# Batch-norm scale, shift and mask as TensorE products in the last phase of a graph kernel

## The chip, the cores and the metric

The kernel runs on one core of one Trainium2 chip. The metric is the device time of one execution in microseconds, the median of the runs shown. The granted TensorE clock is given as a share of 2.4 GHz, so 0.50 is 1.2 GHz.

## What is computed

Four graph layers act on `x` (8 graphs, 2048 nodes, 64 channels) with a 2048 x 2048 adjacency per graph, each followed by a residual and a layer norm. The change touches the end of the fourth:

```python
y = jnp.matmul(adj_matrix, x) + x
y = jnp.matmul(y, weight) + bias
y = y / jnp.maximum(norm, 1e-12)                 # norm of each node's 64 channels
m = mask[..., None]; cnt = jnp.sum(mask)
mean = jnp.sum(y * m, axis=(0, 1)) / cnt         # over all graphs and nodes
var = jnp.sum((y - mean) ** 2 * m, axis=(0, 1)) / cnt
y = ((y - mean) / jnp.sqrt(var + BN_EPS) * gamma + beta) * m
return jax.nn.relu(y)
# then x = layernorm(x + that)
```

Mean and variance run over all eight graphs, so nothing behind them can start before the last graph is through.

## The kernel before

A graph's activations lie as 128 partitions x 16 node tiles x 64 channels (`NC_` = 1024 columns of fp32). Each engine runs a program of its own, written out by hand in order; semaphores tie them. One hardware loop goes over the graphs; in it layers 3 (of the graph before) and 0, 1, 2 are interleaved. For each graph, `stats(b)` on POOL (L1385) multiplies the normalised `y` with the mask into `sq` and subtracts the graph's mean, ACT squares it (L812), DVE sums over tiles (`y_sums`, L1110; `y_squares`, L1119 and L1122). ACT stores `y` to `y_all` in HBM (`y_store`, L820), since SBUF is full of the transposed adjacency `at`; `x` goes to `x3_all`. SP loads the next data into `y` only when that store has landed.

Behind the loop comes the last phase. PE ends the last aggregation (L523) and projects (L448). `y_norm` normalises the last graph, `y_store` stores it, and SP waits for this store and for `at_used` before it reloads all eight `y` (L396) and `x` (L398) into the space of `at`. Meanwhile DVE combines the graphs' statistics in a chain of small instructions (L1237 to L1270); PE helps with two products against a matrix of ones that sum over partitions and broadcast (L710 and L712). The last link gives `scale` and `shift`, one value per channel.

Then eight graphs are normalised in a software pipeline over three engines:

- DVE `z_scale` (L1280): y times scale.
- POOL L1428 adds shift, L1430 multiplies with the mask.
- DVE `z_residual`: relu and residual in one instruction (L1288), sum over channels (L1291), mean (L1293).
- POOL L1436 subtracts the mean; ACT squares (L914).
- DVE `z_deviation`: sum (L1299), scaling (L1301), reciprocal (L1303); ACT takes the root (L923); DVE `z_finish`: three small steps (L1309 to L1313) and the product with the inverse deviation (L1315).
- SP stores the graph (L401).

DVE's order is: residual of b, scale of b+2, deviation of b-1, finish of b-2.

## Time and profile before

| | before |
|---|---|
| median of three runs | 2464.05 us (2462.31 to 2469.86) |
| profiled execution | 2473.12 us |
| its span, first to last instruction | 2471.3 us |
| PE / DVE / ACT / POOL busy over the span | 88% / 53% / 38% / 25% |
| mean granted clock | 0.966 |

The page divides the span into 40 slices; the clock reads 9 tenths in all but the last two, where it reads 5, and there PE is at 1 and 0 tenths. These two slices and a part of the one ahead are the last phase. Times in a timeline are in microseconds from the first instruction. A row's length includes what the instruction waits for inside its engine; "idle before" is what its engine stood still ahead of it, and who released it.

### The profile page before, as it was taken

What the parts mean: (1) busy time and instruction counts of PE and PEld (TensorE: products, weight loads), DVE (VectorE), ACT (ScalarE), POOL (GpSimd) and SP (SyncE); (2) the same over time, 40 slices, a digit from 0 to 9 for tenths busy, and PEclk for the clock granted to TensorE, in tenths of its full rate; (3) what the DMA queues carried; (4) which work ended last, traced back from release to release, by engine and by line L of the source; (5) the groups of instructions that cost most, each with busy time, mean ns of one, the idle gap of its engine ahead of it and who ended that gap; (6) DMA issues with size and microseconds to landing.
All of it is one profiled execution on the core that took longest, in us unless ns stands there. A gap on an engine that the chain in (4) does not pass through costs nothing.

```text
span 2471.3 us, 41602 instructions
## 1 busy us (share of the span) xinstructions
PE 2170.7 (88%) x12788; PEld 990.4 (40%) x12788; DVE 1299.2 (53%) x2629; ACT 946.7 (38%) x1959; POOL 607.9 (25%) x596
## 2 busy tenths in 40 slices
PE   4889899998999989998999989999899989999810
PEld 2345344443445334443444434453344534454300
DVE  6940188313972169511893139721695118921179
ACT  5830177102751057410771127510573117710111
POOL 2410044101440024200441014400242004410055
PEclk9999999999999999999999999999999999999955
DMA  8920688017951389216880179513891168801431
GB/s 225 322 87 18 250 276 275 26 52 286 303 177 43 138 279 305 79 43 245 268 287 27 51 290 300 177 43 148 280 308 64 43 249 277 274 26 51 179 144 68
DMA packets 336873, 431.58 MB, mean 175 GB/s; under 512 B 17138, under 2 KB 280308, under 8 KB 321268
## 3 DMA queue, kind: packets, MB, share of 16 engines
q1 hardware_dynamic: 334048, 420.31, 51.0%
q10 hardware_dynamic: 2708, 9.44, 1.2%
q8 instruction: 106, 1.74, 0.3%
q14 instruction: 11, 0.09, 0.0%
HBM read 417.11 MB, written 12.58 MB: 174 GB/s over the span
## 4 chain that ended last, share of the span: by engine, by line
PE 71%; DMA 11%; DVE 8%; issue 6%; ACT 2%; POOL 1%; SPq 0%; ACTq 0%; DVEq 0%; POOLq 0%
PE acc L523 13%; PE side L415 9%; PE acc L478 9%; PE acc L479 9%; PE acc L480 9%; PE acc L426 8%; DMA pair<-adj 7%; PE acc L543 5%; DMA col_ring<-adj 4%; PE side L418 3%; PE side L468 2%; DVE at L940 1%; PE side L448 1%; ACT gate L726 1%; PE side L433 1%
## 5 line engine op out<-in xcount | busy, mean ns | idle before, releaser
L1339 POOL TENSOR_TENSOR pair<-pair,gate 128x512 f32<-128x512 f32 x256 | 326.0, 1273 | 672.4 <-DVE pair L939 644.7
L415 PE MATMUL side<-ident,col_ring 128*128 128x128 f32 x2048 | 339.8, 289 | 101.5 <-DVE at L940 35.4
L523 PE MATMUL acc<-at,xs 128*64 128x512 f16 x3072 | 392.0, 395 | 26.4 <-DVE xs L1048 23.4
L478 PE MATMUL acc<-at,pair 128*128 128x512 f16 (+1 forms) x1024 | 388.5, 379 | 0.0
L480 PE MATMUL acc<-at,pair 128*128 128x512 f16 (+1 forms) x1024 | 388.1, 379 | 0.0
L479 PE MATMUL acc<-at,pair 128*128 128x512 f16 (+1 forms) x1024 | 388.1, 379 | 0.0
L723 ACT ACTIVATE at<-side 128x512 f32 (+1 forms) x512 | 305.9, 598 | 202.0 <-PE side L415 170.1
L415 PEld LDWEIGHTS side<-ident,col_ring 128*128 128x128 f32 x2048 | 218.6, 142 | 393.2 <-issue 204.1
L940 DVE TENSOR_TENSOR at<-side,at 128x512 f32 (+1 forms) x512 | 349.3, 682 | 0.0
L726 ACT ACTIVATE gate<-side 128x512 f32<-128x512 f32 x512 | 305.0, 596 | 0.1
L426 PE MATMUL acc<-pair,v 128*64 128x512 f32 x1024 | 273.1, 617 | 6.1 <-POOL v L1352 6.1
L523 PEld LDWEIGHTS acc<-at,xs 128*64 128x64 f16 x3072 | 159.7, 112 | 225.0 <-issue 88.5
L801 ACT ACTIVATE ht<-acc 128x512 f32<-128x512 f32 x64 | 38.2, 597 | 524.6 <-PE acc L480 524.6
L1088 DVE TENSOR_TENSOR rows<-side,bias 128x512 f32<-128x512 f32 x64 | 44.0, 688 | 368.2 <-PE side L468 368.2
L1376 POOL TENSOR_TENSOR xs<-x,cbias 128x1024 f32<-128x1024 f32 x8 | 18.8, 2350 | 766.9 <-DVE x L1036 766.9
L939 DVE TENSOR_TENSOR pair<-row_ring,side 128x512 f32<-128x512 f32 x256 | 175.3, 685 | 54.4 <-ACT at L723 40.0
L418 PE MATMUL side<-ur,ul 128*128 128x512 bf16 x512 | 197.5, 386 | 0.0
L991 DVE TENSOR_TENSOR rows<-side,mask 128x512 f32<-128x512 f32 x16 | 11.1, 691 | 340.1 <-PE side L433 340.1
L939 DVE TENSOR_TENSOR pair<-ht,side 128x512 f32<-128x512 f32 x256 | 175.2, 684 | 18.6 <-ACT at L723 14.4
L945 DVE SCALAR_TENSOR_TENSOR pair<-pair,gate 128x512 f32<-128x512 f32 x256 | 174.6, 682 | 0.0
L732 ACT ACTIVATE pair<-pair 128x512 f32<-128x512 f32 x256 | 162.1, 633 | 4.0 <-POOL pair L1339 4.0
L478 PEld LDWEIGHTS acc<-at,pair 128*128 128x128 f16 (+1 forms) x1024 | 101.0, 99 | 139.3 <-issue 28.8
(154 smaller groups left out, 2046.0 us busy)
## 6 DMA issues: line engine op xcount, KB each, us to landing
col_ring<-adj SPq DMA_DIRECT2D x512, 256.0 KB, 5.1
row_ring<-adj SPq DMA_DIRECT2D x128, 512.0 KB, 5.7
ht<-adj SPq DMA_DIRECT2D x128, 512.0 KB, 5.6
pair<-adj SPq DMA_DIRECT2D x56, 1024.0 KB, 6.8
row_ring<-adj SPq DMA_DIRECT2D x32, 1024.0 KB, 4.9
col_ring<-adj SPq DMA_DIRECT2D x32, 1024.0 KB, 7.0
y<-x_in SPq DMA_DIRECT2D x8, 512.0 KB, 4.3
xs<-adj SPq DMA_DIRECT2D x8, 512.0 KB, 3.8
```

Of the source, the lines that this page charges most:

```text
L415: mm = nc.tensor.transpose(turn[:, q % 2, t * P:(t + 1) * P], col_ring[:, q, t, :], ident[:, :])
L418: nc.tensor.matmul(uu[:, q % 2, :], ul[:, bass.ds(i * P, P)], ur[:, q * W:(q + 1) * W], start=True, stop=True).then_inc(uu_done[q], 1)
L426: mm = nc.tensor.matmul(acc[g * C:(g + 1) * C, q, :], v[:, s, :], k_slot[:, s, c:c + W], start=first, stop=last)
L478: nc.tensor.matmul(out_c, hi, at_q(0, j, c), start=start, stop=False)
L479: nc.tensor.matmul(out_c, hi, at_q(1, j, c), start=False, stop=False)
L480: return nc.tensor.matmul(out_c, lo, at_q(0, j, c), start=False, stop=stop)
L523: mm = nc.tensor.matmul(acc[g * C:(g + 1) * C, home, :], xs[:, i, part_ * C:(part_ + 1) * C], at[:, h, i, c:c + W], start=(first and n == ...
L723: nc.scalar.activation(at_q(0, i, q), turn[:, q % 2, :], ACT.Copy).then_inc(at_hi[q], 1)
L726: nc.scalar.activation(gate[:, q % 2, :], uu[:, q % 2, :], ACT.Sigmoid).then_inc(gated[q], 1)
L939: nc.vector.tensor_tensor(k, row_slot(s)[:, q * W:(q + 1) * W], turn[:, q % 2, :], ALU.add).then_inc(row_used[q], 1)
L940: nc.vector.tensor_tensor(at_q(1, i, q), turn[:, q % 2, :], at_q(0, i, q), ALU.subtract)\
L1339: nc.gpsimd.tensor_tensor(k, k, gate[:, 0, :], ALU.mult).then_inc(k_done[q], 1)
```

## The change

y stays masked: POOL multiplies `y` itself with the mask behind the statistics (`y_kept`), and the store waits for that. The last graph's `y` isn't stored and reloaded. SP loads seven `y` as soon as `at` is free.

PE then turns each `y` by eight 128 x 128 transposes into the PSUM tile `side`, ACT copies it to `yt` (channels of two node tiles on the partitions). With these as stationary operands and a diagonal matrix `scale_d` as moving one, eight products per graph give y times scale per node in PSUM; two products more, of the turned mask (16 rows) and `shift_t`, add shift times mask. So z comes out of PSUM, and DVE reads it there in `z_residual`. `fill` products, 3 ahead of each turn and 10, 30 and 20 around the two sum products, write a bank that nobody reads. Centring goes from POOL to ACT: sixteen `Identity` activations per graph, each of 64 columns with the negative mean of its tile as bias. Root and Newton steps are replaced by one power on POOL. The working tiles are kept per graph, and DVE's order becomes: residual of b+2, deviation of b, finish of b-1.

```diff
--- before.py
+++ after.py
@@ -62,7 +62,7 @@
             return [sem(f"{name}{i}") for i in range(n)]
-        y_all = nc.dram_tensor("y_all", (B, P, NC_), F32).ap()
+        y_all = nc.dram_tensor("y_all", (B - 1, P, NC_), F32).ap()
         x3_all = nc.dram_tensor("x3_all", (B, P, NC_), F32).ap()
@@ -189,27 +189,28 @@
...
+        Z_MEAN, Z_VAR, Z_RSTD = [9 * C + k * B * T for k in range(3)]
+        yf = at[:, 0, 0:8, :].rearrange("p a n -> p (a n)").bitcast(F32)
+        xf = at[:, 0, 8:16, :].rearrange("p a n -> p (a n)").bitcast(F32)
+        yt = at[:, 1, 0:8, :].rearrange("p a n -> p (a n)").bitcast(F32)
+        work = at[:, 1, 8:10, :].rearrange("p a n -> p (a n)").bitcast(F32)
+        mask_t = at[0:T, 1, 10, :].bitcast(F32)
+        shift_t = at[0:T, 1, 11, :].bitcast(F32)
+        scale_d = at[:, 1, 12, 0:2 * P].bitcast(F32)
+        def graph(ap, b):
+            return ap[:, b * NC_:(b + 1) * NC_]
+        def graph_tiles(ap, b):
+            return graph(ap, b).rearrange("p (t c) -> p t c", c=C)
+        def z_column(k, b, t=0, n=T):
+            return ht[:, k + b * T + t:k + b * T + t + n]
+        def z_bank(b, h):
+            return acc[:, b % 2 * KP + h, :]
@@ -387,12 +409,10 @@
                         sp.wait_ge(l2_used, b * T + L2_BEFORE[i] + 1 + OPEN_L2)
                     l2_load(b, i)
...
-            sp.wait_ge(y_out, 16 * (B + 2))
+            sp.wait_ge(y_out, 16 * (B + 1))
             sp.wait_ge(x3_out, 16 * (B + 1))
             sp.wait_ge(at_used, B * T + T)
-            for b in range(B):
+            for b in range(B - 1):
                 sp.dma_start(yf[:, b * NC_:(b + 1) * NC_], y_all[b]).then_inc(fy_in[b], 16)
             for b in range(B):
                 sp.dma_start(xf[:, b * NC_:(b + 1) * NC_], x3_all[b]).then_inc(fx_in[b], 16)
...
+            def turn_y(b):
+                if b < B - 1:
+                    pe.wait_ge(fy_in[b], 16)
+                else:
+                    pe.wait_ge(y_kept, B)
+                if b >= 2:
+                    pe.wait_ge(y_t_made, b - 1)
+                src = graph(yf, b) if b < B - 1 else y
+                for k in range(HALF):
+                    h, a = divmod(k, TQ)
+                    mm = nc.tensor.transpose(side[:, b % 2, h, a * P:(a + 1) * P], src[:, k * P:(k + 1) * P], ident[:, :])
+                mm.then_inc(y_turned, 1)
+            def affine(b):
+                pe.wait_ge(y_t_made, b + 1)
+                if b >= 2:
+                    pe.wait_ge(z_step, 2 * (b - 2) + 1)
+                for h in range(2):
+                    nc.tensor.matmul(z_bank(b, h), mask_t[:, b * P:(b + 1) * P], shift_t[:, h * W:(h + 1) * W],
+                                     start=True, stop=False)
+                    for k in range(TQ):
+                        a = b * NC_ + h * W + k * P
+                        mm = nc.tensor.matmul(z_bank(b, h)[:, k * P:(k + 1) * P], yt[:, a:a + P], scale_d,
+                                              start=False, stop=(k == TQ - 1))
+                mm.then_inc(z_mm, 1)
+            pe.wait_ge(evac, evacs(B - 1, 3, KP))
+            for b in range(B):
+                h, a = divmod(b, TQ)
+                mm = nc.tensor.transpose(acc[0:T, h, a * P:(a + 1) * P], mask[:, b * T:(b + 1) * T], ident[:, :])
+            mm.then_inc(mask_turned, 1)
+            turn_y(0)
+            pe.wait_ge(y_bias, B * 2 + OPEN)
+            for b in range(1, B - 1):
+                fill(Q - 1, 3, xs[:, 0:TQ, :].rearrange("p t c -> p (t c)"))
+                turn_y(b)
+            pe.wait_ge(mask_t_made, 1)
             pe.wait_ge(const_made, 2)
             pe.wait_ge(sums_ready, 1)
             nc.tensor.matmul(acc[:, 0, 0:C + 1], all_ones[:, :], ht[:, 0:C + 1], start=True, stop=True).then_inc(sums_mm, 1)
+            fill(Q - 1, 10, xs[:, 0:TQ, :].rearrange("p t c -> p (t c)"))
+            turn_y(B - 1)
+            fill(Q - 1, 30, xs[:, 0:TQ, :].rearrange("p t c -> p (t c)"))
             pe.wait_ge(sums_ready, 2)
             nc.tensor.matmul(acc[:, 1, 0:C], all_ones[:, :], ht[:, 2 * C:3 * C], start=True, stop=True).then_inc(sums_mm, 1)
+            fill(Q - 1, 20, xs[:, 0:TQ, :].rearrange("p t c -> p (t c)"))
+            pe.wait_ge(z_weights, 2)
+            for b in range(B):
+                affine(b)
         @block.scalar
@@ -819,7 +884,7 @@
             def y_store(b):
-                act.wait_ge(y_done, b * 2 + 2)
+                act.wait_ge(y_kept, b + 1)
                 act.dma_start(y_all[bass.ds(b, 1), :, :].rearrange("a p n -> p (a n)"), y[:, :]).then_inc(y_out, 16)
             def layers_0_to_2(b, with_stats=False):
@@ -877,7 +942,6 @@
                 for c in range(KP):
                     evacuate(b, 3, c)
                 y_norm(b)
-                y_store(b)
             start_at_one(act, *gated)
             act.sem_inc(x3_out, 16)
...
+            def y_transposed(b):
+                act.wait_ge(y_turned, b + 1)
+                nc.scalar.activation(graph(yt, b), side[:, b % 2, :, :].rearrange("p h w -> p (h w)"), ACT.Copy)\
+                  .then_inc(y_t_made, 1)
+            act.wait_ge(at_used, B * T + T)
+            act.wait_ge(mask_turned, 1)
+            nc.scalar.activation(mask_t, acc[0:T, 0:KP, :].rearrange("p h w -> p (h w)"), ACT.Copy).then_inc(mask_t_made, 1)
+            for b in range(B - 1):
+                y_transposed(b)
             stats(B - 1)
-            xf = at[:, 0, 8:16, :].rearrange("p a n -> p (a n)").bitcast(F32)
-            sqf = at[:, 1, 0:8, :].rearrange("p a n -> p (a n)").bitcast(F32)
+            y_transposed(B - 1)
             act.wait_ge(var_inverse, 1)
             nc.scalar.activation(ht[:, 4 * C:5 * C], ht[:, 3 * C:4 * C], ACT.Sqrt).then_inc(var_root, 1)
             def z_squares(b):
+                act.wait_ge(z_mean, b + 1)
+                for t in range(T):
+                    xt = graph_tiles(xf, b)[:, t, :]
+                    ins = nc.scalar.activation(xt, xt, ACT.Identity, bias=z_column(Z_MEAN, b, t, 1))
+                ins.then_inc(z_centred, 1)
                 act.wait_ge(z_centred, b + 1)
-                nc.scalar.activation(sqf[:, b * NC_:(b + 1) * NC_], xf[:, b * NC_:(b + 1) * NC_], ACT.Square)\
-                  .then_inc(z_sq, 1)
-            z_squares(0)
+                nc.scalar.activation(graph(yt, b), graph(xf, b), ACT.Square).then_inc(z_sq, 1)
             for b in range(B):
-                if b + 1 < B:
-                    z_squares(b + 1)
-                act.wait_ge(z_inverse, b + 1)
-                w = b % 2 * T
-                nc.scalar.activation(ht[:, ROOT + w:ROOT + w + T], ht[:, INVERSE + w:INVERSE + w + T], ACT.Sqrt)\
-                  .then_inc(z_root, 1)
+                z_squares(b)
         @block.vector
...
-            nc.vector.tensor_tensor(shift, cbias[:, 4, :], shift, ALU.subtract).then_inc(shift_ready, 1)
...
-            def z_scale(b):
-                dve.wait_ge(fy_in[b], 16)
-                nc.vector.tensor_tensor(graph_tiles(yf, b), graph_tiles(yf, b), over_tiles(scale, T, C), ALU.mult)\
-                  .then_inc(z_scaled, 1)
+            link(nc.vector.tensor_tensor(shift, cbias[:, 4, :], shift, ALU.subtract))
+            nc.vector.tensor_tensor(scale_d.rearrange("p (t c) -> p t c", c=C), ident[:, :].rearrange("p (t c) -> p t c", c=C),
+                                    over_tiles(scale, 2, C), ALU.mult).then_inc(z_weights, 1)
+            nc.vector.tensor_tensor(shift_t.rearrange("p (t c) -> p t c", c=C),
+                                    ident[0:T, 0:T].unsqueeze(2).broadcast_to([T, T, C]),
+                                    shift[0:T, :].unsqueeze(1).broadcast_to([T, T, C]), ALU.mult)\
+              .then_inc(z_weights, 1)
...
+                dve.wait_ge(z_mm, b + 1)
+                nc.vector.scalar_tensor_tensor(graph(xf, b), acc[:, b % 2 * KP:b % 2 * KP + KP, :].rearrange("p h w -> p (h w)"),
+                                               0.0, graph(xf, b), ALU.max, ALU.add).then_inc(z_step, 1)
...
+                nc.vector.tensor_tensor(graph_tiles(xf, b), graph_tiles(xf, b),
+                                        z_column(Z_RSTD, b).unsqueeze(2).broadcast_to([P, T, C]), ALU.mult)\
                   .then_inc(z_out, 1)
-            z_scale(0)
-            z_scale(1)
-            for b in range(B + 2):
+            for b in range(2):
+                z_residual(b)
+            for b in range(B + 1):
+                if b + 2 < B:
+                    z_residual(b + 2)
                 if b < B:
-                    z_residual(b)
-                if b + 2 < B:
-                    z_scale(b + 2)
-                if 1 <= b <= B:
-                    z_deviation(b - 1)
-                if b >= 2:
-                    z_finish(b - 2)
+                    z_deviation(b)
+                if b >= 1:
+                    z_finish(b - 1)
         @block.gpsimd
@@ -1388,6 +1440,7 @@
                 nc.gpsimd.tensor_tensor(sq_tiles, y_tiles, spread_mask(b), ALU.mult).then_inc(y_masked, 1)
                 pool.wait_ge(y_shift, b + 1)
                 nc.gpsimd.tensor_tensor(sq_tiles, y_tiles, over_tiles(y_mean, T, C), ALU.add).then_inc(y_diff, 1)
+                nc.gpsimd.tensor_tensor(y_tiles, y_tiles, spread_mask(b), ALU.mult).then_inc(y_kept, 1)
             def y_norm(b):
...
-            pool.wait_ge(shift_ready, 1)
-            for b in range(B + 1):
-                if b < B:
-                    z = yf[:, b * NC_:(b + 1) * NC_].rearrange("p (t c) -> p t c", c=C)
-                    pool.wait_ge(z_scaled, b + 1)
-                    nc.gpsimd.tensor_tensor(z, z, over_tiles(ht[:, 7 * C:8 * C], T, C), ALU.add).then_inc(z_shifted, 1)
-                    pool.wait_ge(z_shifted, b + 1)
-                    nc.gpsimd.tensor_tensor(z, z, spread_mask(b), ALU.mult).then_inc(z_masked, 1)
-                if b >= 1:
-                    r = xf[:, (b - 1) * NC_:b * NC_].rearrange("p (t c) -> p t c", c=C)
-                    m = ht[:, MEANS + (b - 1) % 2 * T:MEANS + ((b - 1) % 2 + 1) * T]
-                    pool.wait_ge(z_mean, b)
-                    nc.gpsimd.tensor_tensor(r, r, m.unsqueeze(2).broadcast_to([P, T, C]), ALU.add).then_inc(z_centred, 1)
+            for b in range(B):
+                pool.wait_ge(z_var, 2 * b + 2)
+                nc.gpsimd.tensor_tensor(z_column(Z_RSTD, b), z_column(Z_VAR, b), half_neg[:, 0:1].broadcast_to([P, T]), ALU.pow)\
+                  .then_inc(z_rstd, 1)
 # ---- launch: one core; the host only arranges the arrays ----
```

## Rows read from the trace of the kernel before

**Rows 1.** By stretch: length; PE, PEld, DVE, ACT, POOL busy (count); clock; DMA share; GB/s.

```profile
2362.60:2380.60 18.00, 1.35 (x4) 1.01 (x4) 16.21 (x25) 2.60 (x3) 2.34 (x1) 0.50 0.95 373
2380.60:2467.90 87.30, 0.00 (x0) 0.00 (x0) 81.07 (x89) 9.40 (x16) 59.11 (x24) 0.50 0.15 60
```

**Rows 2.** Groups by line, 2380.6 to 2471.3: shapes, count, busy us, mean ns, idle.

```profile
L1288 DVE SCALAR_TENSOR_TENSOR at<-at 128x1024 f32<-128x1024 f32 x8 | 16.7, 2083 | 4.3 <-POOL at L1430 4.3
```

**Rows 3.** Timeline of the last graphs: start us, length us, engine, line, operation, tiles.

```profile
2455.86 1.22 DVE L1288 SCALAR_TENSOR_TENSOR at<-at 128x1024 f32<-128x1024 f32 x1
2457.11 1.22 DVE L1291 TENSOR_REDUCE ht<-at 128x16 f32<-128x1024 f32 x1
...
2458.45 1.21 DVE L1299 TENSOR_REDUCE ht<-at 128x16 f32<-128x1024 f32 x1
...
2466.65 1.23 DVE L1315 SCALAR_TENSOR_TENSOR at<-at,ht 128x1024 f32<-128x1024 f32 x1
```

**Rows 4.** Timeline from the last aggregation to the statistics' end.

```profile
2340.36 10.53 PE L523 MATMUL acc<-at,xs 128*64 128x512 f16 x96
...
2351.58 2.00 PE L448 MATMUL acc<-l3ws,rows 64*128 64x64 f32 x32 [0.69 <-ACT rows L793]
...
2364.18 2.34 POOL L1390 TENSOR_TENSOR gate<-y,v 128x1024 f32<-128x1024 f32 x1 [2.24 <-DVE v L1112]
...
2365.15 1.92 DVE L1240 TENSOR_TENSOR at<-y_sum,over 128x512 f32<-128x512 f32 x1
...
2367.11 0.69 DVE L1241 TENSOR_TENSOR at<-at,count 128x512 f32<-128x512 f32 x1
...
2368.56 0.17 DVE L1246 RECIPROCAL ht<-acc 128x1 f32<-128x1 f32 x1
...
2376.94 0.69 PE L712 MATMUL acc<-ht,w2s 128*128 128x64 f32 x2 [10.90 <-DVE ht L1256]
...
2380.49 0.23 DVE L1270 TENSOR_TENSOR ht<-cbias,ht 128x64 f32<-128x64 f32 x1
```

**Rows 5.** Timeline of one graph's statistics in the main loop: POOL, ACT's queue, DVE.

```profile
1052.06 2.35 POOL L1390 TENSOR_TENSOR gate<-y,v 128x1024 f32<-128x1024 f32 x1 [23.28 <-DVE v L1112]
...
1062.15 0.34 ACTq L823 DMA_DIRECT2D y_all<-y  x1
...
1073.27 0.69 DVE L1088 TENSOR_TENSOR rows<-side,bias 128x512 f32<-128x512 f32 x1 [21.29 <-PE side L468]
```

**Rows 6.** Timeline of TensorE: fp32 products and transposes at full and half pace.

```profile
27.70 1.09 PE L415 MATMUL side<-ident,col_ring 128*128 128x128 f32 x4 [0.55 <-DVE at L940]
...
899.84 0.66 PE L415 MATMUL side<-ident,col_ring 128*128 128x128 f32 x4
...
1033.44 2.05 PE L468 MATMUL side<-w1s,ht 128*128 128x128 f32 x16
...
1150.12 1.94 PE L543 MATMUL acc<-col_ring,x 128*64 128x512 f32 x8 [0.55 <-DMA col_ring<-adj]
```

**Rows 7.** ScalarE: two activations in a row (timeline), one of 64, eight of 1024 columns (groups).

```profile
1030.87 1.08 ACT L801 ACTIVATE ht<-side 128x512 f32<-128x512 f32 x2 [3.08 <-PE side L457]
...
L914 ACT ACTIVATE at<-at 128x1024 f32<-128x1024 f32 x8 | 8.5, 1057 | 73.7 <-POOL at L1436 73.7
...
L910 ACT ACTIVATE ht<-ht 128x64 f32<-128x64 f32 x1 | 0.3, 256 | 9.7 <-DVE ht L1260 9.7
```

**Rows 8.** GpSimd's power (groups and timeline), and a VectorE product beside it.

```profile
L1348 POOL TENSOR_TENSOR d<-deg,half_neg 128x1 f32 x112 | 61.9, 552 | 0.0
...
2355.99 3.25 POOL L1397 TENSOR_TENSOR rstd<-rstd,half_neg 128x8 f32<-128x8 f32 x2 [56.86 <-DVE rstd L1181]
...
2357.67 0.69 DVE L1184 TENSOR_TENSOR y<-y,rstd 128x512 f32<-128x512 f32 x1 [0.97 <-POOL rstd L1397]
```

**Rows 9.** Busy time by stretch with the granted TensorE clock (columns as in rows 1).

```profile
40.00:42.00 2.00, 1.21 (x5) 0.85 (x5) 1.41 (x4) 1.08 (x3) 0.00 (x0) 0.57 1.03 320
...
1150.00:1155.00 5.00, 3.01 (x14) 0.97 (x16) 0.00 (x0) 0.00 (x0) 0.00 (x0) 1.00 1.02 424
```

More of the change, by code:

```diff
@@ L191, in build @@
         y_done = sem("y_done")
+        y_kept = sem("y_kept")
         y_out = sem("y_out")
         x3_out = sem("x3_out")
-        fy_in = sems("fy_in", B)
+        fy_in = sems("fy_in", B - 1)
         fx_in = sems("fx_in", B)
@@ L200, in build @@
         var_root = sem("var_root")
-        shift_ready = sem("shift_ready")
-        z_scaled = sem("z_scaled")
-        z_shifted = sem("z_shifted")
-        z_masked = sem("z_masked")
+        mask_turned = sem("mask_turned")
+        mask_t_made = sem("mask_t_made")
+        y_turned = sem("y_turned")
+        y_t_made = sem("y_t_made")
+        z_weights = sem("z_weights")
+        z_mm = sem("z_mm")
         z_step = sem("z_step")
@@ L209, in build @@
         z_var = sem("z_var")
-        z_inverse = sem("z_inverse")
-        z_root = sem("z_root")
-        z_newton = sem("z_newton")
+        z_rstd = sem("z_rstd")
         z_out = sem("z_out")
@@ L292, in build @@
         U_STEPS = W0_STEP + 3 * 4 + 3
-        MEANS, INVERSE, ROOT, NEWTON = [9 * C + k * 2 * T for k in range(4)]
+        Z_MEAN, Z_VAR, Z_RSTD = [9 * C + k * B * T for k in range(3)]
[14 more added lines that the diff above has]
+            return acc[:, b % 2 * KP + h, :]
         OPEN = 1
@@ L564, in add_x, with fill @@
                                              xs[:, t, part_ * C:(part_ + 1) * C], ident16[:, :], start=False, stop=False)
-            def fill(home, count):
+            def fill(home, count, src=at[:, 0, 0, 0:W]):
                 for n in range(count):
-                    nc.tensor.matmul(acc[:, home, :], ident16[:, :], at[:, 0, 0, 0:W], start=True, stop=True)
+                    nc.tensor.matmul(acc[:, home, :], ident16[:, :], src, start=True, stop=True)
             def layer_3(b):
@@ L1213, in _ @@
             y_sums(B - 1)
-            yf = at[:, 0, 0:8, :].rearrange("p a n -> p (a n)").bitcast(F32)
-            xf = at[:, 0, 8:16, :].rearrange("p a n -> p (a n)").bitcast(F32)
-            sqf = at[:, 1, 0:8, :].rearrange("p a n -> p (a n)").bitcast(F32)
-            work = at[:, 1, 8:10, :].rearrange("p a n -> p (a n)").bitcast(F32)
             step = [0]
@@ L1269, in _ @@
             link(nc.vector.tensor_tensor(shift, mu, scale, ALU.mult))
[L1270 to L1281 removed]
+            link(nc.vector.tensor_tensor(shift, cbias[:, 4, :], shift, ALU.subtract))
[5 more added lines that the diff above has]
+              .then_inc(z_weights, 1)
             def z_residual(b):
[L1285 removed]
+                m = z_column(Z_MEAN, b)
                 dve.wait_ge(fx_in[b], 16)
[L1287 to L1289 removed]
+                dve.wait_ge(z_mm, b + 1)
+                nc.vector.scalar_tensor_tensor(graph(xf, b), acc[:, b % 2 * KP:b % 2 * KP + KP, :].rearrange("p h w -> p (h w)"),
+                                               0.0, graph(xf, b), ALU.max, ALU.add).then_inc(z_step, 1)
                 dve.wait_ge(z_step, 2 * b + 1)
@@ L1295, in z_deviation @@
             def z_deviation(b):
-                r = ht[:, INVERSE + b % 2 * T:INVERSE + (b % 2 + 1) * T]
+                var = z_column(Z_VAR, b)
                 dve.wait_ge(z_sq, b + 1)
-                nc.vector.tensor_reduce(r, graph_tiles(sqf, b), AX.X, ALU.add).then_inc(z_var, 1)
+                nc.vector.tensor_reduce(var, graph_tiles(yt, b), AX.X, ALU.add).then_inc(z_var, 1)
                 dve.wait_ge(z_var, 2 * b + 1)
-                nc.vector.tensor_scalar(r, r, 1.0 / C, LN_EPS, ALU.mult, ALU.add).then_inc(z_var, 1)
@@ L1302, in z_deviation @@
-                dve.wait_ge(z_var, 2 * b + 2)
-                nc.vector.reciprocal(r, r).then_inc(z_inverse, 1)
+                nc.vector.tensor_scalar(var, var, 1.0 / C, LN_EPS, ALU.mult, ALU.add).then_inc(z_var, 1)
             def z_finish(b):
-                w = b % 2 * T
-                r, root, newton = [ht[:, k + w:k + w + T] for k in (INVERSE, ROOT, NEWTON)]
-                dve.wait_ge(z_root, b + 1)
-                nc.vector.reciprocal(newton, root).then_inc(z_newton, 1)
-                dve.wait_ge(z_newton, 3 * b + 1)
@@ L1311, in z_finish @@
-                nc.vector.tensor_tensor(newton, newton, r, ALU.mult).then_inc(z_newton, 1)
-                dve.wait_ge(z_newton, 3 * b + 2)
-                nc.vector.tensor_tensor(root, root, newton, ALU.add).then_inc(z_newton, 1)
-                dve.wait_ge(z_newton, 3 * b + 3)
-                nc.vector.scalar_tensor_tensor(graph_tiles(xf, b), graph_tiles(xf, b), 0.5,
-                                               root.unsqueeze(2).broadcast_to([P, T, C]), ALU.mult, ALU.mult)\
-                  .then_inc(z_out, 1)
@@ L1319, in _ @@
[L1319 to L1329 removed]
+                dve.wait_ge(z_rstd, b + 1)
+                nc.vector.tensor_tensor(graph_tiles(xf, b), graph_tiles(xf, b),
+                                        z_column(Z_RSTD, b).unsqueeze(2).broadcast_to([P, T, C]), ALU.mult)\
+                  .then_inc(z_out, 1)
```

12 lines of the change are left out of this document (removed).

## The prediction

> **What bounds the kernel now.** I first read the busy times of the stretches at the end [rows 1]. From 2362.6 to 2380.6 us DVE walks through the statistics, busy 16.21 of 18.00 us. From 2380.6 to 2467.9 comes the normalisation of all eight graphs: 87.3 us with DVE busy 81.07, POOL 59.11, ACT 9.40 and PE idle at granted clock 0.50. So the 105 us of the statistics and the normalisation are what the change can reach, and in 87 of them only DVE and POOL matter.
>
> Next I read what these 81 us are. The lines of that stretch give L1288 a mean of 2083 ns [rows 2]; the last pass alone, when POOL has little left, shows the same line at 1.22 us, the reduces at 1.22 and 1.21, and the last product of a graph at 1.23 [rows 3]. The difference is a wait inside the instruction: while POOL ran L1390 (2364.18 to 2366.52), DVE's L1240 took 1.92 us, its neighbour L1241 of the same shape 0.69 [rows 4]. A DVE instruction with two inputs in SBUF starts when POOL's is over. The bound of the phase is thus DVE stretched by POOL's 24 instructions of 2.46 us on average.
>
> **What the change takes from DVE and POOL.** In the final loop DVE loses L1280 (1024 columns, some 1.2 us per graph), two reciprocals, the Newton steps and all its waits for POOL; POOL loses three large instructions per graph and gets one small power. From start to start, the rows leave per graph: residual 1.25 (2455.86 to 2457.11), mean with its scaling 1.34 (to 2458.45), deviation 1.21 and its scaling some 0.1, product 1.25 [rows 3]. That is 5.15 us, 41 us for eight. Taking z from PSUM instead of SBUF I cost at nothing: DVE then has one SBUF input less.
>
> **Before the final loop.** (a) POOL's new product with the mask, 1024 columns, costs 1.9 to 2.34 us, by its neighbour L1390 [rows 4]; the last one follows L1390 at 2366.5, just where DVE has three two-input instructions in a row, so I charge it whole: 1.9 us on DVE's chain (bounds 0 and 2.3). In graphs 0 to 6 it is free: POOL's product would end about 2 us after 1052.06 + 2.35 = 1054.4, and ACT issues that graph's store at 1062.15; DVE's next instruction starts at 1073.27, after 21.29 us of idle time [rows 5]. If that cover went, it would cost up to 2 us on SP's reload of y, seven times. (b) DVE gets `scale_d` (128 columns, about 0.3 us) and `shift_t` (1024 columns, 1.2 us like the reduce in [rows 3]), plus a link: 1.5 us. It ended L1270 at 2380.72 [rows 4]; the weights are ready at 2380.72 + 1.9 + 1.5 = 2384.1.
>
> (c) SP no longer waits for the last store. PE is done with `at` at 2350.9 [rows 4], and there the 15 loads now start; at the 373 GB/s of [rows 1] their 7.9 MB take 21 us, in the shade of the statistics, and the seven of y, first in line, 10. SP has nothing else queued then. (d) PE's new queue has to stay ahead of DVE. Eight transposes take 1.0 to 1.2 us at full clock (four in 0.66) and 1.6 at half (four in 1.09) [rows 6]. A fill is one f16 product of 512 columns: 96 of them, two side by side, take 10.53 us [rows 4], so 0.22 each. PE ends the projection at 2351.58 + 2.00 = 2353.6 [rows 4]; mask transposes 1.0, first turn 1.1, six rounds of 3 fills and a turn at 0.65 + 1.02: it reaches the first sum product at 2365.7. DVE wants its result at L1246, 2368.56 + 1.9 = 2370.5 [rows 4]: 4.7 us of cover. Then 10 fills (2.2), the turn of graph 7 once masked at about 2369 (1.1), 30 fills (6.5): 2376.7, against sums that are ready at 2376.94 + 1.9 = 2378.8. Then 20 fills, 4.3 us, against DVE's 5.3 us from L712 to the weights. By this PE delays nothing, by one or two us each time. (e) ACT takes over one mask evacuation and eight of y, about 1.0 us each; seven stand ahead of its `Square` for the statistics. PE's last of them comes at 2365.7, so the Square ends at about 2368, needed at 2373.9. Cover 5 us.
>
> **PE in the final loop.** One 128x128 fp32 product is two records of which sixteen take 2.05 us, 0.118 each; eight products 1.9 us. The two rank-16 products with 512 moving columns are two records each; eight such records, again two side by side, last 1.94 us, so four steps of under 0.49; with the drain of the last one off, about 0.45 a record and 1.8 us for the four. Together 3.7 us per graph [rows 6], under DVE's 5.15 if the clock is full. The first graph is exposed: 2384.1 + 3.7 + 0.2 = 2388.0, DVE's start.
>
> **ACT in the final loop.** It now centres as well: 16 pieces of 64 columns with a bias per partition, and the Square of 1.06 that it has already. No row shows such a bias. A single 64-column activation takes 0.26 us, and two in a row overlap by 0.11 (two of 0.597 in 1.08); the Square is in [rows 7] too. So a piece is 0.15 from below; from above I take 0.37, one overlap dearer than the single one. I choose 0.26, because it is the nearest row and the unknown operand can only add to 0.15. Per graph 16 x 0.26 + 1.06 + 0.1 for two handovers = 5.3 us: ACT becomes the tight engine, level with DVE. The Trainium skill (ScalarE: Activation LUTs, What ACT_TABLE_LOAD costs) gives an activation with a pointer bias 280 ns + 0.833 ns per column, less 93 ns in a row: an estimate of 0.24 a piece, by which the sum would end 2 to 3 us earlier; no row here shows it.
>
> **POOL in the final loop.** The power of 1 column takes 0.55 us, two of 8 columns 3.25 [rows 8]. By the straight line 16 columns take 2.9 us. It fits into a graph's 5.3, and DVE's product L1184 kept its 0.69 us beside one [rows 8], so it does not stretch DVE. It stands in the way only once, for the last graph.
>
> **The sum.** DVE has the first mean 2.6 us after 2388.0; ACT needs 8 x 5.3 = 42.4, and 0.3 for means that come late; then the last deviation 1.3, power and handover 3.0, product 1.25: 2438.9. Behind the last product there were 2471.3 - 2467.9 = 3.4 us for store and end [rows 3]. Span 2442.3 instead of 2471.3, 29.0 less. The profiled execution took 2473.1 us, 9 more than the median 2464.05, so I take the difference over: 2435.0. Pieces of 0.15 make DVE the bound and give 5.7 us more; no collision in (a) 1.9 more: 2427. Pieces of 0.37 cost 8 x 1.7 = 14 us: 2449.
>
> **The rivals.** (1) *The clock falls while PE turns y.* PE's work is then transposes and few fills. For it: in layer 0's first stripes, also transposes and few products, the clock read 0.57 at 40 to 42 us with PE busy 1.21 of 2.00. Against it: at 1150 to 1155, busy 3.01 of 5.00, it stood at 1.00 [rows 9]. Price: a round costs 1.28 + 1.64 = 2.9 us, the first sum product comes at 2375, 4.9 after DVE wants it, and the 30 fills then end 3.5 us late: 8 us, 2443. Beside this stands the Trainium skill (TensorE: Matmul & The Clock Gate, Part 4), by which transpose-mode work does not bring the full clock; the layer-0 rows with transposes at full pace [rows 6] do not separate it, since other products lie between.
>
> (2) *The bias makes pieces dear, 0.37 us.* ACT bounds at 7.0 us per graph, 2449 as above.
>
> (3) *The fills do nothing*: clock 0.50 throughout, as now [rows 1]. Turns delay the first sum to 2375, 30 fills take 12.8 us and put the second at 2395, twenty more end at 2403, and an affine takes 7.2 us (both rows doubled), above DVE's 5.15. 2403 + 58 + 13.6 for the last graph's steps + 3.4 = 2478: 6.7 us later than the old span, 2471. Against it: with PE busy only 3.01 of 5.00 us in [rows 9] the clock stood at 1.00, and here it would be busy all the time.
>
> (4) *Slower: ACT's centring.* The span is 2399.5 + 8A, A being ACT's time per graph; it passes the old one at A = 9.0, pieces of 0.49 us, and is 0.3% over at 0.55. At 0.60, more than twice the nearest row, A = 10.7, span 2485, median 2478. Nothing in the rows shows a piece that long; the bias operand is merely unseen.
>
> **How the numbers follow.** A measurement of this kernel tells about 0.3% (7.4 us) from no change. Forecast 2435 (bounds 2427 to 2441): 0.60. Rival 1, 2443: 0.17. Rival 2, 2449: 0.12. Rival 3, 2471: 0.06, within 0.3%. Rival 4, 2478: 0.05. Faster 0.89, same 0.06, slower 0.05. The range takes in forecast, rivals 1 and 2 and a run's own scatter of some 3 us: 2424 to 2452.
>
> **What would show it.** Right: the stretch from the weights to the last product lasts about 55 us instead of 87; DVE's residual stays near 1.22 us; PEclk is 1.0 behind 2354; PE waits for DVE before both sum products and never the reverse; ACT is busy nearly without a gap in the loop. Wrong: the profile shows DVE idle behind PE at L1246 or before a residual (clock), or a centring piece far from 0.26 us, or POOL's power beside stretched DVE instructions. The prediction fails altogether if affines at half clock or centring set a period above 9 us. If DVE sets the period instead, its two reduces and two products are the next bound, and the gain is 35 us.

## The result and the profile after

Over ten executions each, the changed kernel takes 2456.1 us (2449.1 to 2462.5) and the kernel before 2472.5 us (2462.3 to 2475.5): a ratio of 0.9936 with the 95% interval 0.9921 to 0.9952. That is 16.4 us less, where 29 were forecast and where the predicted time was 2435 with 2452 as the upper end. The profiled execution took 2449.1 us, its span is 2447.3.

First the busy times of the last phase, in the columns of [rows 1]: up to the first z product, up to the moment at which the granted clock falls, up to the last z product, and to the end of DVE's work.

```profile
2350.80:2380.80 30.00, 26.06 (x154) 15.47 (x152) 24.51 (x36) 12.63 (x14) 9.84 (x5) 1.00 0.62 245
2380.80:2399.00 18.20, 18.12 (x82) 10.38 (x82) 10.01 (x13) 10.88 (x39) 1.01 (x1) 1.00 0.00 0
2399.00:2429.00 30.00, 29.90 (x79) 17.47 (x78) 19.33 (x24) 23.58 (x81) 17.10 (x5) 0.51 0.18 71
2429.00:2443.90 14.90, 0.00 (x0) 0.00 (x0) 11.32 (x13) 4.98 (x17) 9.52 (x3) 0.50 0.26 106
```

Of the last phase, [rows 1] shows 87.3 us of final loop at clock 0.50 with an idle PE. Here PE is at work for 48 us, without a gap, and that is the surprise of these rows: at 2399 us the clock goes from 1.00 to 0.50 though PE had been busy for 18.12 of 18.20 us, and it stays there for 30 us of which PE works 29.90.

The statistics came out as worked out. Timeline, columns as in [rows 3]:

```profile
2362.68 0.39 PE L768 MATMUL acc<-ht,w2s 128*128 128x65 f32 x2
...
2363.78 2.35 POOL L1443 TENSOR_TENSOR y<-y,mask 128x1024 f32<-128x1024 f32 x1
...
2364.40 2.27 DVE L1309 TENSOR_TENSOR at<-at,count 128x512 f32<-128x512 f32 x1
...
2366.71 0.69 DVE L1310 TENSOR_TENSOR at<-y_sum,at 128x512 f32<-128x512 f32 x1
...
2367.43 0.17 DVE L1314 RECIPROCAL ht<-acc 128x1 f32<-128x1 f32 x1
...
2375.85 0.43 PE L773 MATMUL acc<-ht,w2s 128*128 128x64 f32 x2 [2.11 <-DVE ht L1324]
...
2379.61 1.21 DVE L1341 TENSOR_TENSOR at<-ident,ht 16x1024 f32<-16x1024 f32 x1
...
2380.88 1.12 PE L747 MATMUL acc<-at 16*128 16x512 f32 x2 [0.27 <-DVE at L1341]
```

PE had its first sum product done at 2363.1, four microseconds before DVE wanted it at L1314; before the second it waited (2.11 us), and DVE stood still only for the product itself (0.53 us, in the kernel before 0.79). POOL's added product L1443 collides with L1309, the instruction of [rows 4]'s L1241: 2.27 us instead of 0.69. The rest of the chain keeps its lengths, and L1341 ends at 2380.8.

Then the final loop at full and at half clock:

```profile
2381.93 0.97 PEld L751 LDWEIGHTS acc<-at 128*128 128x128 f32 x8 [0.76 <-issue]
...
2383.01 1.12 PE L747 MATMUL acc<-at 16*128 16x512 f32 x2
...
2384.07 1.16 PE L751 MATMUL acc<-at 128*128 128x128 f32 x8
...
2385.33 1.22 DVE L1351 SCALAR_TENSOR_TENSOR at<-acc,at 128x1024 f32<-128x1024 f32 x1 [4.51 <-PE acc L751]
...
2388.05 3.93 ACT L991 ACTIVATE at<-at,ht 128x64 f32<-128x64 f32 x16 [10.56 <-DVE ht L1356]
...
2397.99 2.92 POOL L1476 TENSOR_TENSOR ht<-ht,half_neg 128x16 f32<-128x16 f32 x1 [31.86 <-DVE ht L1364]
...
2398.17 1.22 DVE L1351 SCALAR_TENSOR_TENSOR at<-acc,at 128x1024 f32<-128x1024 f32 x1 [0.26 <-PE acc L751]
...
2402.79 2.08 PE L751 MATMUL acc<-at 128*128 128x128 f32 x8
...
2404.79 2.07 PE L747 MATMUL acc<-at 16*128 16x512 f32 x2
2404.97 1.23 DVE L1351 SCALAR_TENSOR_TENSOR at<-acc,at 128x1024 f32<-128x1024 f32 x1 [1.66 <-PE acc L751]
...
2406.80 2.08 PE L751 MATMUL acc<-at 128*128 128x128 f32 x8
...
2409.07 3.80 POOL L1476 TENSOR_TENSOR ht<-ht,half_neg 128x16 f32<-128x16 f32 x1 [3.01 <-DVE ht L1364]
```

A half of a graph's z products is one pair of `L747` records and eight of `L751`. At full clock halves follow each other every 2.14 us (2380.88, 2383.01), at half clock every 4.0 (2402.79, 2406.80). At half clock DVE's residual L1351 waits 1.7 to 2.9 us for PE in each graph: the eight start at 2385.33, 2389.61, 2393.89, 2398.17, then 2404.97, 2412.99, 2421.00 and 2429.01, the last four 8.0 us apart. The chain of work that ended last runs through PE's z products without a break from 2380.9 to 2428.9: here PE sets the time.

In the tables of the experiments, three stretches divide the last phase. "Statistics" is from DVE's first bias instruction for the last graph (2353.63 before) to its first residual, "loop" from there to the end of the last product, "tail" from there to the end of the span. "Clock" says how long after the first z product the granted clock fell.

| kernel | statistics | loop | tail | clock in the loop |
|---|---|---|---|---|
| before | 33.6 | 80.6 | 3.4 | 0.50 throughout, no z products |
| the prediction | 34.4 | 50.9 | 3.4 | 1.00 |
| changed, first profile | 34.5 | 58.6 | 3.4 | fell after 18.5 us |
| changed, `e1_again` | 35.9 | 64.4 | 3.4 | fell after 12 us |
| changed, `e12_again` | 34.5 | 64.3 | 3.4 | fell after 12 us |
| `e3_dense_moving` | 35.9 | 58.6 | 3.5 | fell after 18 us |
| `e7_masked_in_place` | 33.0 | 67.9 | 3.4 | fell after 8 us |
| `e11_loop_fills` | 35.9 | 51.4 | 3.4 | fell after 18 us, back 3 us later |
| `e10_rows32` | 35.9 | 47.9 | 3.5 | held |
| `e6_rows64` | 34.5 | 47.9 | 3.4 | held |
| `e2_rows128` | 33.9 | 48.7 | 3.4 | held |
| `e9_rows128_timed` | 33.9 | 48.7 | 3.4 | held |
| `e4_no_rank16` | 32.2 | 48.7 | 3.4 | fell after 19 us, back 3 us later |
| `e5_no_fills` | 38.4 | 71.0 | 3.4 | 0.50 from the statistics on |
| `e8_rows128_in_place` | 32.4 | 48.7 | 3.4 | held |

What starts the last phase varies from profile to profile (its bias instruction came at 2347.6 to 2357.9 us), whatever the kernel; that is the main loop's scatter, and it is why the stretches are compared and not the spans.

### The profile page after: what moved, and what is told of

Read it like the earlier page. It is cut to its first block, busy times and chain, and to the rows that moved or that the text cites. A ratio compares the mean times of both kernels' runs of the same rounds, so it can differ in the third digit from the quotient of the medians.

```text
span 2447.3 us, 42218 instructions
## 1 busy us (share of the span) xinstructions
PE 2225.6 (91%) x13000; PEld 1032.7 (42%) x13098; DVE 1261.5 (52%) x2591; ACT 985.2 (40%) x2088; POOL 592.7 (24%) x588
## 4 chain that ended last, share of the span: by engine, by line
PE 72%; DMA 12%; DVE 7%; issue 5%; ACT 2%; POOL 1%; SPq 0%; ACTq 0%; POOLq 0%; DVEq 0%
PE acc L543 13%; PE side L435 9%; PE acc L498 9%; PE acc L500 9%; PE acc L499 9%; PE acc L446 8%; DMA pair<-adj 7%; PE acc L563 5%; DMA col_ring<-adj 4%; PE side L488 2%; PE side L438 2%; PE side L468 1%; DVE at L1013 1%; PE acc L751 1%; ACT gate L791 1%
## 5 line engine op out<-in xcount | busy, mean ns | idle before, releaser
L543 PE MATMUL acc<-at,xs 128*64 128x512 f16 x3072 | 389.2, 393 | 35.5 <-DVE xs L1121 26.7
L543 PEld LDWEIGHTS acc<-at,xs 128*64 128x64 f16 x3072 | 158.6, 112 | 225.3 <-issue 85.3
L438 PE MATMUL side<-ur,ul 128*128 128x512 bf16 x414 | 158.2, 382 | 0.0
```

What stands on the lines that cost most here:

```text
L438: nc.tensor.matmul(uu[:, q % 2, :], ul[:, bass.ds(i * P, P)], ur[:, q * W:(q + 1) * W], start=True, stop=True).then_inc(uu_done[q], 1)
L543: mm = nc.tensor.matmul(acc[g * C:(g + 1) * C, home, :], xs[:, i, part_ * C:(part_ + 1) * C], at[:, h, i, c:c + W], start=(first and n == ...
```

## The experiments

The first question was whether the fall of the clock repeats, and the second which property of the z products it belongs to: the 16 rows of the mask-and-shift products, or their operands, mostly zeros.

**`e1_again`**, the changed kernel unaltered.

> The changed kernel unaltered, for a second look at the moment at which TensorE's clock falls and for its time beside the kernel before on one chip. In the first profile the clock fell at 2399.5 us, 18.6 us after the first z product (2380.9), with TensorE busy without a gap, and a graph's products went from 4.28 to 8.02 us. Theory A (the fall belongs to the kind of work that the z products are): it falls again within the final loop, 10 to 20 us behind its start, and the time is 0.5 to 0.9% under the kernel before. Theory B (a chance event of one execution): no fall within the loop, about 10 us less than the first profile, 1.1% under.

Measured: 2459.9 us, 0.9951 of the kernel before (0.9919 to 0.9982). The clock fell again, after 12 us, and the loop took 64.4. So it is no chance of one execution, but its moment is. There was another, shorter dip ahead of it, from 2379.7 to 2383.1 us, in the fills behind the second sum product; the statistics took 1.3 us more for it.

**`e2_rows128`**: the same two products per graph and half, but with 128 rows, of which 112 are zeros.

```diff
-        mask_t = at[0:T, 1, 10, :].bitcast(F32)
-        shift_t = at[0:T, 1, 11, :].bitcast(F32)
+        mask_t = at[:, 1, 10, :].bitcast(F32)
+        shift_t = at[:, 1, 11, :].bitcast(F32)
...
+            pool.wait_ge(at_used, B * T + T)
+            nc.gpsimd.memset(mask_t, 0.0).then_inc(cleared, 1)
+            nc.gpsimd.memset(shift_t, 0.0).then_inc(cleared, 1)
```

> The rank-16 products get 128 rows instead of 16: turned mask and shift are padded with zero rows, the result is unchanged and so is the number of columns and passes. Theory A1 (the fall comes from products that use few rows of the array): the clock stays at 1.00 through the final loop, which is then some 10 us shorter than in the changed kernel. Theory A2 (from fp32 products with mostly zero operands): it falls as before, since the added rows are zeros and the diagonal operand is still one; the time is that of the changed kernel within 3 us.

Its busy times, from the first z product to the last, and behind it:

```profile
2383.00:2414.00 31.00, 28.71 (x160) 20.60 (x160) 24.89 (x31) 24.18 (x85) 12.43 (x4) 1.00 0.09 36
2414.00:2435.60 21.60, 0.00 (x0) 0.00 (x0) 15.38 (x19) 14.92 (x52) 16.13 (x5) 0.53 0.30 120
```

The clock held at 1.00 until PE had nothing more to do, and the loop took 48.7 us, 10 to 19 less than in the profiles with 16 rows. Theory A1 stands, A2 falls: the operands had more zeros than before. A second effect shows in the timeline:

```profile
2384.92 1.02 PE L748 MATMUL acc<-at 128*128 128x512 f32 x2
...
2385.78 0.86 PEld L752 LDWEIGHTS acc<-at 128*128 128x128 f32 x7 [0.24 <-issue]
...
2386.67 1.02 PE L748 MATMUL acc<-at 128*128 128x512 f32 x2
2386.94 1.23 DVE L1354 SCALAR_TENSOR_TENSOR at<-acc,at 128x1024 f32<-128x1024 f32 x1 [3.93 <-PE acc L752]
...
2390.44 1.23 DVE L1354 SCALAR_TENSOR_TENSOR at<-acc,at 128x1024 f32<-128x1024 f32 x1 [0.82 <-PE acc L752]
```

Halves now follow each other every 1.75 us instead of 2.14. With 16 rows, the weight load of L751 waited 0.76 us behind the mask product (in the rows of after); with 128 rows the first of these loads starts while the mask product runs (2385.35), and it and the next wait 0.24 each.

**`e3_dense_moving`** tested the same pair of theories from the other side.

```diff
-            nc.vector.tensor_tensor(scale_d.rearrange(...), ident[:, :].rearrange(...),
+            nc.vector.tensor_tensor(scale_d.rearrange(...), all_ones[:, :].rearrange(...),
```

> The moving operand of the eight 128x128 products per graph is dense (ones times scale) instead of diagonal, so z is another sum and the output another one; instructions and their shapes are the same. Theory A2 (mostly zero operands let the clock fall): the clock stays at 1.00 and the final loop is some 10 us shorter. Theory A1 (few rows) or any theory of the shapes alone: it falls as in the changed kernel, and the time is the same within 3 us.

```profile
2381.00:2398.00 17.00, 17.00 (x81) 10.08 (x80) 9.78 (x12) 10.68 (x38) 0.81 (x1) 1.00 0.00 0
2399.00:2420.00 21.00, 21.00 (x56) 12.22 (x54) 13.53 (x17) 17.85 (x61) 12.36 (x4) 0.50 0.19 76
```

Same fall, same loop (58.6 us), to the tenth that of the first profile. The zeros of the diagonal operand have no part in it.

**`e4_no_rank16`** left the mask-and-shift products out.

> The two rank-16 products per graph (mask times shift) are left out, so the shift is missing from z. TensorE's work per graph falls from 4.28 to about 2.2 us at full clock and from 8.0 to 4.0 at half, under DVE's 5.15 and ACT's 4.9 either way. If TensorE at half clock is what cost the rest of the gain, the final loop is 11 to 14 us shorter than the changed kernel's even if the clock falls; DVE waits for TensorE only before its first residual. If ACT's centring is the bound (the prediction's sum), it gains only the 2.1 us of the first graph.

Measured: loop 48.7 us and 2436.0 us of span, 11.3 under the first profile. The loop is 9.9 us shorter than in that profile, a little less than the 11 to 14 expected (15.7 shorter than in `e1_again`). DVE waited for PE only at the start. The clock did fall here too, at 2400.5, without any 16-row product, but here PE had been idle between the graphs: it was busy 12.16 of 18.00 us from 2381 to 2399, and had just stood still for 4.01 us. One graph's products ran almost wholly at half clock, 3.65 us instead of 2.02, and DVE did not wait for them. So what costs time is PE's length at half clock where it exceeds the period of the other engines; a whole loop at half clock, 4.0 us per graph against 5.06, was not seen and is an estimate. Without PE in the way, ACT is the next bound: its 4.91 us per graph follow each other without a gap from 2386.6 to 2426.0, and at the end DVE waits for it (1.75 and 2.35 us before the last two deviations).

**`e10_rows32` and `e6_rows64`** took 32 and 64 rows of the same padded tiles.

> 32 rows instead of 16 (clock fell) or 64 (clock held), the rest zero rows. Either outcome narrows the place: if the clock holds, loop 48 us from the first residual to the last product with a step of 4.28 us per graph at its start; if it falls, 58 to 68 us.

> Between the changed kernel (16 rows) and the one with 128: the rank-16 products take 64 rows, 48 of them zero. The steps between a 512-column product and the next 128-column one were 0.78 us per graph shorter with 128 rows, and the clock held until TensorE had no more work. If it is the number of rows that tells for the clock, it either falls later than 18 us after the first z product or holds; if only a product that leaves most of the array idle lets it fall, 64 rows hold it. If 128 rows were needed, it falls as with 16: loop 58 to 64 us from the first residual to the last product, against 48.7 with 128 rows.

Here are the stretches of their z products, first 32 rows, then 64:

```profile
2388.00:2422.00 34.00, 34.00 (x158) 19.52 (x157) 24.91 (x30) 26.02 (x92) 12.38 (x4) 1.00 0.08 32
```

```profile
2380.00:2413.00 33.00, 33.00 (x156) 19.57 (x156) 25.30 (x31) 26.45 (x94) 12.81 (x4) 1.00 0.09 38
```

Both held the clock and both kept halves 2.14 us apart (a loop of 47.9 us). That separates the two effects. Halves at 1.75 us were had only with 128 rows, holding the clock with 32 too, and only the clock matters: at 2.14 us a half, PE is still faster than DVE. PE was busy all the time with 16 rows (18.12 of 18.20 us) as with 32 and 64, so neither the busy share nor the wait of 0.76 us tells the kernels apart; the number of rows does. Each of these two rests on one execution. That their loops are even 0.7 us shorter than that with 128 rows comes from the last graph: POOL's last power took 2.9 us there, and 3.8 in `e2_rows128`, where it met a product of DVE's.

**`e5_no_fills`** left the fills out.

> All unread products are left out; the products of the change stay. Theory F (the fills carry the clock over the statistics, but it falls in the final loop anyway): the clock is at 0.50 from the statistics on, so the first four graphs' products take 8.0 instead of 4.28 us too: about 15 us more than the changed kernel in the final loop, less up to 1 us that the turns then save. Rival 3 of the prediction with its price for the fills themselves (they delay the sums at half clock) does not apply, since there are none. Rival: TensorE is off the path by then and the fills are worth nothing: the same time within 3 us.

Measured: 2468.5 us, 0.9985 of the kernel before (0.9967 to 1.0004), no change that can be told. Clock and products:

```profile
2361.00:2366.00 5.00, 4.28 (x33) 3.34 (x32) 2.68 (x3) 3.60 (x4) 2.32 (x2) 1.00 1.02 418
2366.00:2371.00 5.00, 1.14 (x9) 0.79 (x7) 4.90 (x6) 2.59 (x3) 4.57 (x2) 0.92 1.03 410
2371.00:2376.00 5.00, 1.97 (x8) 1.57 (x8) 4.72 (x9) 2.31 (x2) 0.09 (x1) 0.50 0.70 279
```

```profile
2380.77 0.69 PE L770 MATMUL acc<-ht,w2s 128*128 128x64 f32 x2 [7.66 <-DVE ht L1320]
2386.04 2.07 PE L747 MATMUL acc<-at 16*128 16x512 f32 x2 [4.59 <-DVE at L1337]
```

The turns, transposes alone, ran to 2366.7 with the clock at 1.00 up to 2370; then PE had too little to do. From the first z product on, a half took 4.0 us, and the loop 71.0. The statistics grew by 4 us as well, since the first graph's products took 8.0 instead of 4.3. The expected 15 us more in the loop are 12.4 against the first profile and 6.6 against `e1_again` and `e12_again`, in which the clock fell earlier. In medians the fills are worth 8 to 12 us of a gain of 12 to 16.

**`e11_loop_fills`** kept the 16 rows and put three full-size f16 products behind each graph's z products.

> The changed kernel with its 16-row products, and three unread f16 products of full size behind each graph's z products, 0.65 us at full clock: 4.28 + 0.65 = 4.93 us per graph, still under DVE's 5.06. Theory (the clock falls because the 16-row products are half of TensorE's time and nothing dense stands beside them): the clock holds or falls later, 48 to 52 us from the first residual to the last product. If it falls anyway, the fills only add: 8.0 + 1.3 = 9.3 us per graph at half clock, 65 to 75 us.

```profile
2379.00:2397.00 18.00, 18.00 (x83) 9.79 (x82) 8.86 (x10) 10.76 (x38) 0.00 (x0) 1.00 0.00 0
2397.00:2401.00 4.00, 4.00 (x14) 2.29 (x13) 2.39 (x4) 3.97 (x14) 2.90 (x1) 0.57 0.00 0
2401.00:2421.00 20.00, 19.10 (x92) 10.64 (x90) 18.85 (x24) 18.38 (x67) 13.41 (x4) 1.00 0.21 83
```

The clock fell as late as in the first profile, but for 3 us only, and came back with PE at the same mix of work. Loop 51.4 us, span 2438.2. In the changed kernel it never came back before PE was done.

**`e7_masked_in_place`** removed the collision: POOL masks y itself, the sums are taken over y, and `y_kept` is gone.

```diff
-                nc.gpsimd.tensor_tensor(sq_tiles, y_tiles, spread_mask(b), ALU.mult).then_inc(y_masked, 1)
+                nc.gpsimd.tensor_tensor(y_tiles, y_tiles, spread_mask(b), ALU.mult).then_inc(y_masked, 1)
...
-                nc.gpsimd.tensor_tensor(y_tiles, y_tiles, spread_mask(b), ALU.mult).then_inc(y_kept, 1)
```

> POOL masks y in place before the statistics instead of making a masked copy and masking y again afterwards, so the added POOL product of each graph is gone and with it the collision with DVE behind the last graph. Theory: from the last graph's first bias instruction to the first residual DVE takes 1.6 to 2.1 us less than the 34.5 and 35.9 us of the changed kernel's two profiles. Rival: the collision was hidden and nothing changes there (within 0.5 us). The clock falls in the final loop as in the changed kernel.

```profile
2359.32 1.90 POOL L1439 TENSOR_TENSOR y<-y,mask 128x1024 f32<-128x1024 f32 x1 [0.81 <-DVE y L1256]
...
2364.57 1.91 DVE L1307 TENSOR_TENSOR at<-y_sum,over 128x512 f32<-128x512 f32 x1
...
2366.52 0.69 DVE L1308 TENSOR_TENSOR at<-at,count 128x512 f32<-128x512 f32 x1
```

L1308, in the place of L1309, is back at 0.69 us, and the statistics take 1.6 us less than in the first profile (and 2.9 less than in `e1_again`, whose statistics had the dip of the clock). In this execution the clock fell only 8 us into the loop,

```profile
2385.00:2389.00 4.00, 4.00 (x20) 2.24 (x19) 2.62 (x3) 0.43 (x2) 0.00 (x0) 1.00 0.00 0
2390.00:2395.00 5.00, 5.00 (x15) 3.05 (x15) 2.62 (x3) 4.97 (x19) 0.00 (x0) 0.50 0.00 0
```

so that the loop took 67.9 us and the gain was hidden: the span is 2457.2.

**`e8_rows128_in_place`, `e9_rows128_timed` and `e12_again`** are the timed ones.

> 128-row products together with masking in place: DVE's period of 5.06 us sets the final loop. First residual 32 us after the last graph's first bias instruction, 48.7 us from there to the last product, 3.4 behind: about 2437 in a profile whose last phase starts at 2353, and 34 to 36 us (1.4%) under the kernel before.

> Only the zero rows, timed: turned mask and shift padded to 128 rows, nothing else. If TensorE's half clock is the whole of what the changed kernel lacks, the ratio to the kernel before is 0.988 (29 us under, the gain that was predicted), and the step from the first residual to the last product is 48.7 us in the profile. If the scatter of the changed kernel (2449 to 2468 us) has another source than the moment of the fall, these executions scatter as widely; else they lie within 10 us.

> The changed kernel once more, beside the padded one on the same chip: 0.993 to 0.996 of the kernel before, and in the profile a fall of the clock within the final loop, at a moment that I can't name (it came 18.6, 15 and, in the kernel with masking in place, 7.6 us after the first z product).

| kernel | median | ratio to before | 95% interval |
|---|---|---|---|
| changed (`e12_again`) | 2459.7 | 0.9944 | 0.9920 to 0.9968 |
| 128 rows (`e9_rows128_timed`), same chip | 2440.1 | 0.9869 | 0.9845 to 0.9894 |
| 128 rows and masking in place (`e8_rows128_in_place`) | 2440.0 | 0.9872 | 0.9851 to 0.9892 |

With zero rows the change brings 1.3%, twice what it brought without. Masking in place adds nothing that these intervals show, though its 1.6 us stand in the profile (32.4 against 33.9 us). The 31.4 us that `e8_rows128_in_place` gained are less than the 34 to 36 expected. Nor does the clock rest on the profiled executions alone: its mean over the span was 0.973 to 0.980 in all 21 executions of the changed kernel and 0.982 to 0.987 in all 12 with 128 rows.

On the scatter, the first branch of the expectation of `e9_rows128_timed` came true: its executions lie between 2432.0 and 2446.7, 15 us apart and not within 10, no narrower than the 11 of `e12_again`. The moment of the fall is thus not what scatters the executions most; the ten microseconds of the main loop are the likelier source. (The expectation of `e12_again` gives 15 us for the fall in `e1_again`; the profile shows 12.)

## Why the prediction was wrong

**The step that failed** is "PE in the final loop": 3.7 us per graph, "under DVE's 5.15 if the clock is full", and the condition taken as given. It was put into two rivals, and both had the low clock elsewhere: rival 1 let the clock fall while PE turns y, where it stood at 1.00, and rival 3 let it be low throughout. I argued against rival 3 with PE's busy share, 3.01 of 5.00 us in [rows 9] at clock 1.00. That row says nothing about the z products: those of L543 in it use all 128 rows. A busy share does not say how many rows a product uses, and the runs showed that this counts: products with 16 rows lost the clock within the loop in each of the five profiles that entered it at full clock with no fills between, and with 32, 64 and 128 rows none of five did. At half clock a graph's products take 8.0 us, above DVE's 5.06, and PE sets the loop: 58.6 to 67.9 us instead of 47.9 to 48.7. What I should have seen is that nothing in the trace of before shows a stretch with half of PE's time in 16-row products, so that its clock had to be bounded from both sides like any unseen resource. The price of rival 3's affine, 7.2 us, was somewhat low too: twice 3.7 is 7.4, and it measured 8.0.

**The sizes.** 16-row products cost 4.28 us per graph at full clock, not 3.7: [rows 6] were read from products whose weight loads were not held up. It cost 0.6 us once, for the first graph. From the median of the changed kernel's three profiled loops, 64.3 us, to the 50.9 forecast there are 13.4 us; the padded kernel's 48.7 shows that with the clock held the forecast was right to 2.2 us. Two errors make these up, an ACT period of 4.91 us instead of 5.3 (3.1 us less over eight graphs) and a last power of 3.8 us instead of 2.9 (0.9 more).

**Right, by the same steps.** DVE's intrinsic loop, 5.15 us per graph: 5.06. The weights: 1.5 us for the two added instructions, 1.4 measured (2379.41 to 2380.82). The collision charged at 1.9 us: 1.6 by `e7_masked_in_place`. PE ahead of both sum products, the turns in their cover, the loads of y from 2348.1: as forecast. The statistics took 34.5 us where the sum has 34.4, closer than its terms were: the first graph's products cost 0.6 us more, the collision and the weights 0.4 less. Masking in graphs 0 to 6 at nothing: no experiment separates it, and the main loop's scatter would hide a microsecond.

**ACT.** A centring piece was put at 0.26 us; sixteen take 3.93 and 3.91, so 0.245 each. The Trainium skill's figures (ScalarE: Activation LUTs, What ACT_TABLE_LOAD costs), an estimate of 0.24, were nearer than my nearest row, and the trace agrees with them. Rivals 2 and 4, with dearer pieces, fall with this. The chain of the sum itself, eight ACT periods behind the first mean, holds once the clock does. In `e2_rows128` ACT works without a gap from the first mean to the last square, and at the end DVE waits for it:

```profile
2389.66 3.93 ACT L993 ACTIVATE at<-at,ht 128x64 f32<-128x64 f32 x16 [9.98 <-DVE ht L1359]
...
2427.96 1.06 ACT L996 ACTIVATE at<-at 128x1024 f32<-128x1024 f32 x1
...
2429.05 1.22 DVE L1365 TENSOR_REDUCE ht<-at 128x16 f32<-128x1024 f32 x1 [1.81 <-ACT at L996]
...
2430.56 3.80 POOL L1482 TENSOR_TENSOR ht<-ht,half_neg 128x16 f32<-128x16 f32 x1 [1.71 <-DVE ht L1367]
...
2434.39 1.23 DVE L1372 TENSOR_TENSOR at<-at,ht 128x1024 f32<-128x1024 f32 x1 [2.79 <-POOL ht L1482]
```

From 2389.66 to 2429.02 these are 39.4 us, eight times 4.92. DVE's 5.06 us set the step between the residuals of the middle graphs only; its last graphs have no residual left and catch up with ACT. By these rows a gain on DVE alone would be worth little here.

**POOL.** The power of 16 columns took 2.92 us alone, as forecast by the straight line, but 3.80 where it met DVE's product (2409.07 against L1369 at 2408.90). I had asked only whether the power stretches DVE. By the times it is POOL that is held up until DVE's two-input instruction is over: that ends at 2410.12, and the power's end at 2412.87 less its 2.92 us is 2409.95. DVE waits for POOL in the last three graphs only (1.45, 0.30 and 1.63 us in the first profile), and the last of these powers lies on the path: 0.9 us more where it collides, as in the lines above.

**The median.** I carried over that the profiled execution of before was 9 us above the median of its three executions. Ten executions have their median at 2472.5, so the profile was typical and the three were not. By the difference alone, 29.0 us under 2472.5, the forecast would have been 2443.5; the range's upper end would have lain at 2461 and held the time, with the step above as wrong as before. The error of the gain remains: 29 forecast, 16.4 measured.

**The rule on transposes.** The Trainium skill (TensorE: Matmul & The Clock Gate, Part 4) has transpose-mode work not bring the full clock. The stretch from 2361 to 2366 us in `e5_no_fills` shows transposes alone, 4.28 of 5.00 us, with the clock still at 1.00; it had been full before. Nothing here shows whether transposes could raise it.

**What stays open.** Why products with few rows let the clock fall, why the fall comes after 8 us in one execution and after 18 in another, and why fills behind each graph brought the clock back in `e11_loop_fills`. The dips during the fills of `e1_again`, `e3_dense_moving`, `e10_rows32` and `e11_loop_fills` (1.3 us of statistics each) are measured, not explained. Each begins 0.8 to 1.1 us behind the 2.1 us in which PE waits for the second sum, but the same wait stands in the profiles without a dip, the first one and `e12_again` among them.

## What to carry to other kernels

Give each stretch of new TensorE work its clock as a term of the sum with both ends, and ask of the row that it rests on whether its products use as many rows of the array as the new ones. A product with few rows can be padded with zero rows at no cost in columns; here that turned a gain of 0.6% into 1.3%. And when a faster engine takes over work, work out its period at half clock: if that fits too, as the estimate of 4.0 us under 5.06 does in `e4_no_rank16`, the clock matters less.

## What the runs showed of the hardware

- The granted clock fell from 1.00 to 0.50 behind 18.20 us in which TensorE was busy for 18.12, half of it with fp32 products of 16 of 128 rows; with 32 rows it stood at 1.00 for 34 us.
- Behind a product of 16, 32 or 64 rows the next weight load of 128 rows waited 0.76 us, behind one of 128 rows 0.24 us.
- The content of the operands did not matter: zero rows held the clock, and a dense moving operand did not.
- A POOL instruction that starts beside a two-input DVE instruction is stretched (2.92 to 3.80 us), as DVE's is beside POOL's (0.69 to 2.27).
- ScalarE's 128x64 activation with a bias per partition took 0.245 us in a row of sixteen.
